# Row sums of two masked attentions: 0/1 matmuls replaced by GpSimd and VectorE sums whose inverse is turned by four matmuls

## The chip, the cores and the metric

One core of a Trainium2 chip runs the whole program. The metric is device time in microseconds (us); lower is better. The engines are TensorE (PE; PEld is its weight load), VectorE (DVE), ScalarE (ACT), GpSimd (POOL) and SyncE (SP, which here issues DMAs). Each engine runs its own instructions strictly in program order and waits on semaphores that the others raise.

## What is computed

The reference is a four-layer decoder of 128 sequences with 64 tokens of 128 features. Each layer is a gated cross attention on a context and then a gated feed-forward. The attentions (16 heads of 8 features) matter here. In layers 1 and 2 (counted from 0) they are masked:

```python
scores = jnp.einsum('bhqd,bhkd->bhqk', qh, kh) * scale
scores = jnp.where(mask == 0, jnp.float32(-1000000000.0), scores)
probs = jax.nn.softmax(scores, axis=-1)
attn = jnp.einsum('bhqk,bhkd->bhqd', probs, vh)
...
x = x + jnp.tanh(g_xattn[n]) * (concat @ Wo.T + bo)
```

The softmax's denominator, the sum of a row's 64 exponentials for each of 16 heads and each token, is what the change computes in another way.

## The kernel before

The 8192 tokens are 64 tiles of 128 (two sequences each), and four tiles are a chunk, so an attention has 16 chunks. The four attentions and the feed-forwards between them are stages with a barrier between each two. Attentions 0 to 2 are written as a function `attention(lay)` on each engine, with a `turn(i, u)` for chunk u that goes over the four tiles s = 0 to 3; attention 3 has a function of its own. `ahead(u, s, n)` is the tile n places further on. The order of work is written out by hand, engine by engine.

A tile goes through these steps. TensorE's `scores` (L1085; the mask's matmuls are L1103, the products L1108) fills psS, the one buffer for scores, which holds one tile's 16 x 64 scores for 128 tokens. VectorE's `shift` (L1546) takes each row's maximum (L1553), subtracts it and writes to one of two buffers `sc` in SBUF (L1555), which frees psS. ScalarE's `exps` (L760) takes the exponential in place (L762). TensorE's `p_turn` (L1112) turns the tile by eight transposes (L1117) into psT, and ScalarE's `p_high` (L764, L768) copies that to SBUF as pT. TensorE's `weigh` (L1120) multiplies pT by the values into psO (L1131, sixteen matmuls) and by a matrix of zeros and ones into psY (L1137, eight matmuls); the latter gives each row sum, repeated for the eight features of its head and already turned as psO is.

Once a chunk ScalarE's `inverse` (L770) reads the sums of four tiles from psY by a logarithm (L773) and an exponential of its negative (L775); VectorE's `normalise` (L1557, L1560) multiplies psO by it, which frees psO for the next chunk. TensorE's `out_proj` (L1151, L1158) projects the chunk one turn later, and VectorE's `x_update` (L1562, L1566) adds it to the residual.

In the same turn the chunk after next is normed: VectorE's `ln_stats` (L1523; L1525, L1529) at s=1, then GpSimd's `ln` (L467; L470 and the power L472), then VectorE's `ln_apply` (L1532, L1540) at s=2, then TensorE's `ln_t` (L1044) and ScalarE's `xt` (L700, L711) at s=3. In layer 1 GpSimd's `y_sum` (L513, L517) and VectorE's `combine` (L1574, L1578) bring in the result of the expert stage ahead of it, and GpSimd's `x_bias` (L505, L510) adds a bias to the residual; in layer 2 VectorE's `masks` (L1569, L1572) prepares the next chunk's mask instead. A chunk u computes the norm of chunk u+2 only up to u = 14.

VectorE's order in a turn is: at s=0 the shift of tile (u,2), the combine and the update (or the update and the masks); at s=1 the shift of (u,3) and the statistics; at s=2 the shift of (u+1,0) and the application; at s=3 the shift of (u+1,1); then the normalisation. ScalarE's order at each s is `p_high` of the next tile and `exps` of the one after, with `q_out` at s=1 and `xt` at s=3 ahead of them, and with `v_out` at s=0 and `k_out` at s=2 behind; then `inverse`.

Of the kernel before, what the change touches and what calls it, by code (L numbers as in the profile page):

```python
# [16 lines left out]
P = 128  # L17
# [24 lines left out]
RSTEPS = {1: 13}  # L42
REXP = {1: (7,)}
QUSES = [5, 3, 3, 3]
ATT = [0, 1, 3, 5]
FFP = {1: 2, 2: 4}

# [14 lines left out]
def program(nc, a, out):  # L62
# [4 lines left out]
    with ExitStack() as ctx:  # L67
        def sb(name, shape, dt=F32):
            return ctx.enter_context(nc.sbuf_tensor(name, shape, dt))
# [6 lines left out]
        def sem(name):  # L76
            sems[name] = ctx.enter_context(nc.semaphore(name))
            return sems[name]
# [29 lines left out]
        aT = sb("aT", [P, CW])  # L108
        rden = sb("rden", [P, CW])
        mx = sb("mx", [P, H])  # L110
        ident = sb("ident", [P, P])
        cosk = sb("cosk", [P, SEQ])
        sink = sb("sink", [P, SEQ])
# [82 lines left out]
        s_ps, s_max, s_sub, p_ok, t_ps, pt_ok, pv_ps, rd_ok, at_sb = map(  # L196
            sem, ("s_ps", "s_max", "s_sub", "p_ok", "t_ps", "pt_ok", "pv_ps", "rd_ok", "at_sb"))
        s_go, ln_d = map(sem, ("s_go", "ln_d"))
        bv_ok, gb_ps, gb_ok, x_b, y_ps, x_up = map(sem, ("bv_ok", "gb_ps", "gb_ok", "x_b", "y_ps", "x_up"))
        m_ok, b2_ps, b2_ok = map(sem, ("m_ok", "b2_ps", "b2_ok"))  # L200
        x_g = sem("x_g")
# [3 lines left out]
        MO = {}  # L205
        for n in (0, 3):
            MO[n] = {k: sem(f"m_{k}{n}") for k in (
                "mv", "ve", "rstd", "xn", "xt_ps", "xt_sb", "r_ps", "seq", "exp", "rank_ps", "sc_done",
                "cnt_ps", "tab", "t_ps", "t_sb", "up_ps", "act_ok", "h_ok", "dn_ps", "y_ok",
                "row", "y2", "b_ok", "c_ok", "lg", "rk", "nrm")}  # L210
            for k in range(WBUF):
                MO[n][f"xl{k}"] = sem(f"m_xl{k}_{n}")
                MO[n][f"wl{k}"] = sem(f"m_wl{k}_{n}")
                MO[n][f"ys{k}"] = sem(f"m_ys{k}_{n}")
            for k in range(4):
                MO[n][f"sd{k}"] = sem(f"m_sd{k}_{n}")
                MO[n][f"yi{k}"] = sem(f"m_yi{k}_{n}")
        su_ps, su_act, su_h, sd_ps, su_x = map(sem, ("su_ps", "su_act", "su_h", "sd_ps", "su_x"))
        zero_done, pad_done = map(sem, ("zero_done", "pad_done"))
        q8_ok, q16_ok, f_ps, f16_ok, fb_ok, x_f = map(sem, ("q8_ok", "q16_ok", "f_ps", "f16_ok", "fb_ok", "x_f"))  # L220
# [33 lines left out]

        def qbase(lay):
            return NP * sum(QUSES[:lay]) + (lay + 1 if lay else 0)

        def ahead(u, s, by):

# [176 lines left out]
        def _(pool):  # L436
# [76 lines left out]
            def y_sum(i, u):  # L513
# [3 lines left out]
                e.tensor_tensor(yin[u % 2][:, :, 0, :], yin[u % 2][:, :, 0, :], yin[u % 2][:, :, 1, :], ALU.add)\  # L517
                    .then_inc(m["y2"], 1)

            def attention(lay):  # L520
                if lay == 0:
                    rope_k(None, 0)
                if lay == 1:
                    y_sum(None, 0)
                    y_sum(None, 1)
                ln(ATT[lay], None, 0)
                if lay == 0:
                    rope_v(None, 0)
                    rope_k(None, 1)
                ln(ATT[lay], None, 1)  # L530
                if lay != 2:
                    e.wait_ge(gb_ok, lay - lay // 3 + 1)

                def turn(i, u):
                    if lay == 0:
                        rope_v(i, u + 1)
                    if lay == 1 and u + 2 < CHUNKS:
                        y_sum(i, u + 2)
                    if i is not None or u + 2 <= CHUNKS:
                        ln(ATT[lay], i, u + 2)  # L540
                    x_bias(lay, i, u)
                    if lay == 0:
                        rope_k(i, u + 2)

                turn(None, 0)
                turn(None, 1)
                with e.Fori(0, (CHUNKS - 4) // 2) as i:
                    turn(i, 2)
                    turn(i, 3)
                turn(None, CHUNKS - 2)  # L550
                turn(None, CHUNKS - 1)
# [141 lines left out]
        def _(act):  # L693
# [74 lines left out]
                e.activation(pT[:, s % 2, :], psT[:, :], ACT.Copy).then_inc(pt_ok, 1)  # L768

            def inverse(lay, i, u):  # L770
                e.wait_ge(pv_ps, val(i, u, LT, K0 + lay * TILES + LT))
                e.wait_ge(at_sb, val(i, u, 1, K0 + lay * CHUNKS))
                e.activation(rden[:, :], psY[:, :], ACT.Ln).then_inc(ln_d, 1)  # L773
                e.wait_ge(ln_d, val(i, u, 1, lay * CHUNKS + 1))
                e.activation(rden[:, :], rden[:, :], ACT.Exp, scale=-1.0).then_inc(rd_ok, 1)  # L775

            def bias_out(lay):

# [8 lines left out]
            def attention(lay):  # L787
                e.preload_act_table_set("natural_log_exp_and_others")
                bias_out(lay)
                k_out(lay, None, 0)  # L790
                v_out(lay, None, 0)
                xt(ATT[lay], None, 0)
                q_out(lay, None, 0)
                k_out(lay, None, 1)
                xt(ATT[lay], None, 1)
                exps(lay, None, 0, 0)
                exps(lay, None, 0, 1)
                p_high(lay, None, 0, 0)

                def turn(i, u):  # L800
                    for s in range(LT):
                        if s == 1:
                            q_out(lay, i, u + 1)
                        if s == 3 and (i is not None or u + 2 <= CHUNKS):
                            xt(ATT[lay], i, u + 2)
                        p_high(lay, i, *ahead(u, s, 1))
                        exps(lay, i, *ahead(u, s, 2))
                        if s == 0:
                            v_out(lay, i, u + 1)
                        if s == 2:  # L810
                            k_out(lay, i, u + 2)
                    inverse(lay, i, u)

                turn(None, 0)
                turn(None, 1)
                with e.Fori(0, (CHUNKS - 4) // 2) as i:
                    turn(i, 2)
                    turn(i, 3)
                turn(None, CHUNKS - 2)
                turn(None, CHUNKS - 1)  # L820
# [218 lines left out]
        def _(pe):  # L1039
# [80 lines left out]
            def weigh(lay, i, u, s):  # L1120

                b = u % 2
                if s == 0:
                    v_ready(e, lay, i, u)
                    e.wait_ge(at_sb, val(i, u, 1, lay * CHUNKS + K0))
                e.wait_ge(pt_ok, val(i, u, LT, lay * NT + s + 1 + K0))
                for half in range(2):
                    for hi in range(2):
                        for c in range(4):
                            at = (c + 4 * hi) * P + 64 * half  # L1130
                            e.matmul(psO[32 * c:32 * c + 32, s * P + 64 * half:s * P + 64 * half + 64],  # L1131
                                     v2[:, b, 2 * s + half, 64 * c + 16 * hi:64 * c + 16 * hi + 32],
                                     pT[:, s % 2, at:at + 64], start=(hi == 0), stop=(hi == 1))
                for hi in range(2):
                    for c in range(4):
                        at = (c + 4 * hi) * P
                        m = e.matmul(psY[32 * c:32 * c + 32, s * P:(s + 1) * P], ones2[:, hi, :], pT[:, s % 2, at:at + P],  # L1137
                                     start=(hi == 0), stop=(hi == 1))
                m.then_inc(pv_ps, 1)

            def bias_row(lay):

# [18 lines left out]
            def attention(lay):  # L1161
# [12 lines left out]
                def turn(i, u):  # L1174
                    for s in range(LT):
# [4 lines left out]
                            ln_t(ATT[lay], i, u + 2)  # L1180
                        p_turn(lay, i, *ahead(u, s, 1))
                        weigh(lay, i, u, s)
                        if s == 0:
                            v_proj(lay, i, u + 1)
                        if s == 2:
# [302 lines left out]
        def _(dve):  # L1488
# [57 lines left out]
            def shift(lay, i, u, s):  # L1546

                n = val(i, u, LT, lay * NS + s + 1)
                e.wait_ge(s_ps, val(i, u, LT, K0 + lay * NS + s + 1))

                e.wait_ge(t_ps, val(i, u, LT, K0 + lay * NT + s - 1))
                src = v3(psS[:, :], H)
                e.tensor_reduce(mx[:, :], src, AX, ALU.max).then_inc(s_max, 1)  # L1553
                e.wait_ge(s_max, n)
                e.tensor_tensor(sc[:, s % 2], src, over_keys(mx[:, :]), ALU.subtract).then_inc(s_sub, 1)  # L1555

            def normalise(lay, i, u):  # L1557
                e.wait_ge(rd_ok, val(i, u, 1, lay * CHUNKS + 1))
                e.wait_ge(y_ps, val(i, u, 1, K0 + lay * CHUNKS))
                e.tensor_tensor(aT[:, :], psO[:, :], rden[:, :], ALU.mult).then_inc(at_sb, 1)  # L1560

            def x_update(lay, i, u):  # L1562
# [25 lines left out]
            def attention(lay):  # L1588
# [10 lines left out]
                ln(ATT[lay], None, 1)  # L1599
                for s in range(2):  # L1600
                    shift(lay, None, 0, s)

                def turn(i, u):
                    more = i is not None or u + 2 <= CHUNKS
                    for s in range(LT):
# [11 lines left out]
                            ln_stats(i, u + 2)  # L1617
                        if s == 2 and more:
                            ln_apply(ATT[lay], i, u + 2)
                    normalise(lay, i, u)  # L1620

                turn(None, 0)
# [625 lines left out]
```

## Time and profile before

| what | value |
|---|---|
| time, median of 3 runs | 3193.7 us (3193.41 to 3201.14) |
| time of the profiled execution | 3217.96 us |
| its span | 3216.0 us |
| PE busy | 2493.2 us (78%) |
| DVE busy | 1569.8 us (49%) |
| ACT busy | 1382.4 us (43%) |
| POOL busy | 980.2 us (30%) |

The profile is of one execution, which took longer than the median run. The span is the time from its first instruction to its last; 1.96 us of its own time lie around that. Busy shares are means over all stages. The two masked attentions lie at about 1071 to 1390 us and 1925 to 2227 us of the span. In a timeline each line is a run of equal instructions: start, length, engine, line and operation, what is written and read, and in brackets how long the engine had idled and whose result ended that. A line of the windows gives a stretch, its length, the busy us (and instructions) of PE, PEld, DVE, ACT and POOL, the granted TensorE clock as a share of full speed, the DMA engines' busy share and GB/s.

### The profile page before, as it was taken

What the parts mean: (1) busy time and instruction counts of PE and PEld (TensorE: products, weight loads), DVE (VectorE), ACT (ScalarE), POOL (GpSimd) and SP (SyncE); (2) the same over time, 40 slices, a digit from 0 to 9 for tenths busy, and PEclk for the clock granted to TensorE, in tenths of its full rate; (3) what the DMA queues carried; (4) which work ended last, traced back from release to release, by engine and by line L of the source; (5) the groups of instructions that cost most, each with busy time, mean ns of one, the idle gap of its engine ahead of it and who ended that gap; (6) DMA issues with size and microseconds to landing.
All of it is one profiled execution on the core that took longest, in us unless ns stands there. A gap on an engine that the chain in (4) does not pass through costs nothing. (4 is left out here: it accounts for less than half of the span.)

```text
span 3216.0 us, 74899 instructions
## 1 busy us (share of the span) xinstructions
PE 2493.2 (78%) x28202; PEld 1778.3 (55%) x28202; DVE 1569.8 (49%) x4283; ACT 1382.4 (43%) x1992; POOL 980.2 (30%) x1052
## 2 busy tenths in 40 slices
PE   4888855529999699989999969997248888268883
PEld 2555533318888355557777745554125555157773
DVE  3555544424444477732222227776757888422332
ACT  2555533313332366644545526664026655134441
POOL 4444436643444111200000000000111255724444
PEclk9999986659999799989999979999569999589997
DMA  3010101125665222100000001111001111156666
GB/s 101 22 22 23 22 15 41 38 72 178 198 194 172 90 55 54 49 11 0 0 0 0 0 26 41 44 41 34 0 24 28 38 47 50 51 157 191 193 189 218
DMA packets 143776, 219.56 MB, mean 68 GB/s; under 512 B 27178, under 2 KB 94514, under 8 KB 143027
## 3 DMA queue, kind: packets, MB, share of 16 engines
q1 hardware_dynamic: 96930, 90.25, 10.9%
q10 hardware_dynamic: 29232, 90.37, 8.9%
q0 software_dynamic: 17408, 36.21, 3.3%
q8 instruction: 128, 2.10, 0.3%
q14 instruction: 78, 0.63, 0.1%
HBM read 157.48 MB, written 43.61 MB: 63 GB/s over the span
## 5 line engine op out<-in xcount | busy, mean ns | idle before, releaser
L1553 DVE TENSOR_REDUCE mx<-psS 128x16 f32<-128x1024 f32 x264 | 322.7, 1222 | 295.4 <-PE psS L1108 287.2
L662 POOL DMA_INDIRECT yg<-ysb,yidx x288 | 280.2, 973 | 414.9 <-DVE ysb L2017 190.4
L768 ACT ACTIVATE work<-psT 128x1024 f32<-128x1024 f32 x260 | 266.5, 1025 | 210.1 <-PE psT L1117 207.8
L470 POOL TENSOR_TENSOR ve<-mv,eps 128x4 f32<-128x4 f32 x102 | 20.5, 201 | 1099.8 <-DVE mv L1529 1097.6
L762 ACT ACTIVATE work<-work 128x1024 f32<-128x1024 f32 x264 | 278.7, 1056 | 143.5 <-DVE work L1555 135.2
L1555 DVE TENSOR_TENSOR work<-psS,mx 128x1024 f32<-128x1024 f32 x264 | 323.3, 1225 | 9.0
L1117 PEld LDWEIGHTS psT<-ident,work 128*128 128x128 f32 x2080 | 237.2, 144 | 144.4 <-issue 91.2
L1108 PE MATMUL psS<-kexp,qT 64*64 64x512 f32 x2112 | 293.9, 628 | 29.8 <-DMA kexp<-kT 18.5
L1117 PE MATMUL psT<-ident,work 128*128 128x128 f32 x2080 | 284.7, 281 | 2.5 <-ACT work L768 1.8
L1393 PEld LDWEIGHTS psY<-w_ffn,work 128*128 128x128 f32 x2016 | 247.6, 192 | 9.3 <-DVE work L1988 1.2
L1393 PE MATMUL psY<-w_ffn,work 128*128 128x128 f32 x2016 | 248.4, 275 | 1.7 <-DVE ysb L2011 1.0
L1131 PE MATMUL psO<-work,v 128*32 128x64 f32 x8192 | 170.1, 223 | 8.4 <-issue 7.8
L1137 PE MATMUL psY<-work,ones 128*32 128x128 f32 x4096 | 165.4, 274 | 4.6 <-issue 4.5
L1443 PEld LDWEIGHTS psO<-w_ffn,work 128*128 128x128 f32 x1024 | 131.3, 192 | 60.5 <-issue 49.7
L1443 PEld LDWEIGHTS psY<-w_ffn,work 128*128 128x128 f32 x1024 | 131.9, 192 | 53.5 <-issue 53.5
L1131 PEld LDWEIGHTS psO<-work,v 128*32 128x32 f32 x8192 | 128.3, 110 | 53.8 <-issue 45.9
L626 POOL DMA_INDIRECT xg<-gio,posi x128 | 125.7, 982 | 101.0 <-DVE gio L1879 61.6
L1057 PE MATMUL psX<-ident,xn 128*128 128x128 f32 x408 | 76.4, 318 | 103.1 <-DVE xn L1540 103.1
L1540 DVE TENSOR_SCALAR xn<-x_sb,mv,rstd 128x128 f32 (+1 forms) x408 | 120.6, 361 | 66.1 <-POOL rstd L472 60.7
L1358 PE MATMUL psX<-ident,xin 128*128 128x128 f32 x288 | 56.2, 277 | 113.7 <-DMA xin<-xg 112.9
L1443 PE MATMUL psO<-w_ffn,work 128*128 128x128 f32 x1024 | 133.2, 276 | 4.2 <-ACT work L901 4.2
L1057 PEld LDWEIGHTS psX<-ident,xn 128*128 128x128 f32 x408 | 52.1, 160 | 149.5 <-DVE xn L1540 82.3
(278 smaller groups left out, 4614.4 us busy)
## 6 DMA issues: line engine op xcount, KB each, us to landing
w_ffn<-in_wmoe ACTq DMA_DIRECT2D x72, 578.0 KB
w_ffn<-in_wmoe ACTq DMA_DIRECT2D x72, 576.0 KB
ctxT<-in_ctxT SPq DMA_DIRECT2D x76, 256.0 KB, 2.8
xin<-xg SPq DMA_DIRECT2D x144, 132.0 KB
kexp<-kT SPq DMA_DIRECT2D x1152, 16.0 KB
gio<-yg SPq DMA_DIRECT2D x16, 512.0 KB, 4.1
work<-yg SPq DMA_DIRECT2D x16, 512.0 KB, 6.4
yg<-ysb,yidx POOLq DMA_INDIRECT x288
```

Of the source, the lines that this page charges most:

```text
L662: e.indirect_dma_start(out=yg, out_offset=bass.IndirectOffsetOnAxis(ap=yidx[:, b, t:t + 1], axis=0), in_=ysb[:, b, t, :], in_offset=None, ...
L762: e.activation(sc[:, s % 2], sc[:, s % 2], ACT.Exp).then_inc(p_ok, 1)
L768: e.activation(pT[:, s % 2, :], psT[:, :], ACT.Copy).then_inc(pt_ok, 1)
L1057: m = e.transpose(psX[:, t * P:(t + 1) * P], xn[:, t, :], ident[:, :])
L1108: m = e.matmul(psS[64 * half:64 * half + 64, 512 * k:512 * k + 512], qT[64 * k:64 * k + 64, b, c:c + SEQ], kexp[64 * k:64 * k + 64, b, :, ...
L1117: m = e.transpose(psT[:, r * P:(r + 1) * P], sc[:, s % 2, 2 * r:2 * r + 2, :].rearrange("p a b -> p (a b)"), ident[:, :])
L1131: e.matmul(psO[32 * c:32 * c + 32, s * P + 64 * half:s * P + 64 * half + 64], v2[:, b, 2 * s + half, 64 * c + 16 * hi:64 * c + 16 * hi + 3 ...
L1137: m = e.matmul(psY[32 * c:32 * c + 32, s * P:(s + 1) * P], ones2[:, hi, :], pT[:, s % 2, at:at + P], start=(hi == 0), stop=(hi == 1))
L1393: mm = e.matmul(psY[:, t * D:(t + 1) * D], mh[:, b, k * SLOT + t * P:k * SLOT + (t + 1) * P], w[:, d0 + k * D:d0 + (k + 1) * D], start=(k ...
L1443: m = e.matmul(y[:, t * D:(t + 1) * D], hbuf[:, n % 4, t * P:(t + 1) * P], w_ffn[:, 2048 + hb * D:2048 + (hb + 1) * D], start=(hb == 0 and ...
L1553: e.tensor_reduce(mx[:, :], src, AX, ALU.max).then_inc(s_max, 1)
L1555: e.tensor_tensor(sc[:, s % 2], src, over_keys(mx[:, :]), ALU.subtract).then_inc(s_sub, 1)
```

## The change

In layers 1 and 2 (`SUMS`) the 0/1 matmuls of `weigh` are left out. Instead GpSimd's `halve` adds the two halves of each head's 64 exponentials (128 x 512 results in one of two buffers `hsum`), and VectorE's `sums` reduces those to 16 sums a token (`den`). Once a chunk ScalarE's `reciprocals` takes the logarithm of the 64 sums of a token (four tiles) and the exponential of the negative, each written eight times (`rec`, 128 x 512). TensorE's `turn_rec` turns them by four matmuls into psY, and ScalarE's `inverse` becomes a copy from psY. The new calls are put into the turns of all four engines as the diff shows. Semaphores that no longer fit in number are dropped elsewhere without moving work; the lines for that are cut below.

```diff
--- before.py
+++ after.py
@@ -42,6 +42,7 @@
 RSTEPS = {1: 13}
 REXP = {1: (7,)}
 QUSES = [5, 3, 3, 3]
+SUMS = (1,2)
 ATT = [0, 1, 3, 5]
 FFP = {1: 2, 2: 4}
 
@@ -108,6 +109,9 @@
         aT = sb("aT", [P, CW])
         rden = sb("rden", [P, CW])
         mx = sb("mx", [P, H])
+        den = sb("den", [P, LT, H])
+        hsum = sb("hsum", [P, 2, H, SEQ // 2])
+        rec = sb("rec", [P, LT, H, DH])
         ident = sb("ident", [P, P])
         cosk = sb("cosk", [P, SEQ])
         sink = sb("sink", [P, SEQ])
@@ -196,6 +200,8 @@
         s_ps, s_max, s_sub, p_ok, t_ps, pt_ok, pv_ps, rd_ok, at_sb = map(
             sem, ("s_ps", "s_max", "s_sub", "p_ok", "t_ps", "pt_ok", "pv_ps", "rd_ok", "at_sb"))
         s_go, ln_d = map(sem, ("s_go", "ln_d"))
+        den_ok, rec_ok, rec_t = map(sem, ("den_ok", "rec_ok", "rec_t"))
+        half_ok = sem("half_ok")
         bv_ok, gb_ps, gb_ok, x_b, y_ps, x_up = map(sem, ("bv_ok", "gb_ps", "gb_ok", "x_b", "y_ps", "x_up"))
         m_ok, b2_ps, b2_ok = map(sem, ("m_ok", "b2_ps", "b2_ok"))
         x_g = sem("x_g")
...
@@ -254,6 +261,10 @@
 
         def qbase(lay):
             return NP * sum(QUSES[:lay]) + (lay + 1 if lay else 0)
+
+        def sum_base(lay):
+
+            return CHUNKS * sum(n in SUMS for n in range(lay))
 
         def ahead(u, s, by):
 
@@ -517,6 +528,13 @@
                 e.tensor_tensor(yin[u % 2][:, :, 0, :], yin[u % 2][:, :, 0, :], yin[u % 2][:, :, 1, :], ALU.add)\
                     .then_inc(m["y2"], 1)
 
+            def halve(lay, i, u, s):
+                e.wait_ge(p_ok, val(i, u, LT, lay * NS + s + 1))
+                if i is not None or LT * u + s >= 2 or sum_base(lay) > 0:
+                    e.wait_ge(den_ok, val(i, u, LT, LT * sum_base(lay) + s - 1))
+                e.tensor_tensor(hsum[:, s % 2], sc[:, s % 2, :, 0:SEQ // 2], sc[:, s % 2, :, SEQ // 2:SEQ], ALU.add)\
+                    .then_inc(half_ok, 1)
+
             def attention(lay):
                 if lay == 0:
                     rope_k(None, 0)
@@ -530,15 +548,25 @@
                 ln(ATT[lay], None, 1)
                 if lay != 2:
                     e.wait_ge(gb_ok, lay - lay // 3 + 1)
+                if lay in SUMS:
+                    halve(lay, None, 0, 0)
 
                 def turn(i, u):
                     if lay == 0:
                         rope_v(i, u + 1)
+                    if lay in SUMS:
+                        halve(lay, i, *ahead(u, 0, 1))
                     if lay == 1 and u + 2 < CHUNKS:
                         y_sum(i, u + 2)
                     if i is not None or u + 2 <= CHUNKS:
                         ln(ATT[lay], i, u + 2)
+                    if lay in SUMS:
+                        halve(lay, i, *ahead(u, 1, 1))
                     x_bias(lay, i, u)
+                    if lay in SUMS:
+                        halve(lay, i, *ahead(u, 2, 1))
+                        if i is not None or u + 1 < CHUNKS:
+                            halve(lay, i, *ahead(u, 3, 1))
                     if lay == 0:
                         rope_k(i, u + 2)
 
@@ -768,11 +796,26 @@
                 e.activation(pT[:, s % 2, :], psT[:, :], ACT.Copy).then_inc(pt_ok, 1)
 
             def inverse(lay, i, u):
+                if lay in SUMS:
+                    e.wait_ge(rec_t, val(i, u, 1, sum_base(lay) + 1))
+                    e.wait_ge(at_sb, val(i, u, 1, K0 + lay * CHUNKS))
+                    e.activation(rden[:, :], psY[:, :], ACT.Copy).then_inc(rd_ok, 1)
+                    return
                 e.wait_ge(pv_ps, val(i, u, LT, K0 + lay * TILES + LT))
                 e.wait_ge(at_sb, val(i, u, 1, K0 + lay * CHUNKS))
                 e.activation(rden[:, :], psY[:, :], ACT.Ln).then_inc(ln_d, 1)
                 e.wait_ge(ln_d, val(i, u, 1, lay * CHUNKS + 1))
                 e.activation(rden[:, :], rden[:, :], ACT.Exp, scale=-1.0).then_inc(rd_ok, 1)
+
+            def reciprocals(lay, i, u):
+                e.wait_ge(den_ok, val(i, u, LT, LT * (sum_base(lay) + 1)))
+                e.activation(den[:, :, :], den[:, :, :], ACT.Ln).then_inc(ln_d, 1)
+                e.wait_ge(ln_d, val(i, u, 1, lay * CHUNKS + 1))
+                if i is not None or u > 0 or sum_base(lay) > 0:
+                    e.wait_ge(rec_t, val(i, u, 1, sum_base(lay)))
+                e.activation(rec[:, :, :, :].rearrange("p t h d -> p (t h) d"),
+                             den[:, :, :].rearrange("p t (h b) -> p (t h) b", b=1).broadcast_to([P, LT * H, DH]),
+                             ACT.Exp, scale=-1.0).then_inc(rec_ok, 1)
 
             def bias_out(lay):
 
@@ -803,6 +846,8 @@
                             q_out(lay, i, u + 1)
                         if s == 3 and (i is not None or u + 2 <= CHUNKS):
                             xt(ATT[lay], i, u + 2)
+                        if s == 3 and lay in SUMS:
+                            reciprocals(lay, i, u)
                         p_high(lay, i, *ahead(u, s, 1))
                         exps(lay, i, *ahead(u, s, 2))
                         if s == 0:
@@ -1128,15 +1173,22 @@
                     for hi in range(2):
                         for c in range(4):
                             at = (c + 4 * hi) * P + 64 * half
-                            e.matmul(psO[32 * c:32 * c + 32, s * P + 64 * half:s * P + 64 * half + 64],
-                                     v2[:, b, 2 * s + half, 64 * c + 16 * hi:64 * c + 16 * hi + 32],
-                                     pT[:, s % 2, at:at + 64], start=(hi == 0), stop=(hi == 1))
-                for hi in range(2):
+                            m = e.matmul(psO[32 * c:32 * c + 32, s * P + 64 * half:s * P + 64 * half + 64],
+                                         v2[:, b, 2 * s + half, 64 * c + 16 * hi:64 * c + 16 * hi + 32],
+                                         pT[:, s % 2, at:at + 64], start=(hi == 0), stop=(hi == 1))
+                for hi in range(0 if lay in SUMS else 2):
                     for c in range(4):
                         at = (c + 4 * hi) * P
                         m = e.matmul(psY[32 * c:32 * c + 32, s * P:(s + 1) * P], ones2[:, hi, :], pT[:, s % 2, at:at + P],
                                      start=(hi == 0), stop=(hi == 1))
                 m.then_inc(pv_ps, 1)
+
+            def turn_rec(lay, i, u):
+                e.wait_ge(rec_ok, val(i, u, 1, sum_base(lay) + 1))
+                e.wait_ge(at_sb, val(i, u, 1, lay * CHUNKS + K0))
+                for t in range(LT):
+                    m = e.matmul(psY[:, t * P:(t + 1) * P], rec[:, t, :, :].rearrange("p h d -> p (h d)"), ident[:, :], start=True, stop=True)
+                m.then_inc(rec_t, 1)
 
             def bias_row(lay):
 
@@ -1180,6 +1232,8 @@
                             ln_t(ATT[lay], i, u + 2)
                         p_turn(lay, i, *ahead(u, s, 1))
                         weigh(lay, i, u, s)
+                        if s == 3 and lay in SUMS:
+                            turn_rec(lay, i, u)
                         if s == 0:
                             v_proj(lay, i, u + 1)
                         if s == 2:
@@ -1549,14 +1603,25 @@
                 e.wait_ge(s_ps, val(i, u, LT, K0 + lay * NS + s + 1))
 
                 e.wait_ge(t_ps, val(i, u, LT, K0 + lay * NT + s - 1))
+                if lay in SUMS and (i is not None or LT * u + s >= 2):
+                    e.wait_ge(half_ok, val(i, u, LT, LT * sum_base(lay) + s - 1))
                 src = v3(psS[:, :], H)
                 e.tensor_reduce(mx[:, :], src, AX, ALU.max).then_inc(s_max, 1)
                 e.wait_ge(s_max, n)
                 e.tensor_tensor(sc[:, s % 2], src, over_keys(mx[:, :]), ALU.subtract).then_inc(s_sub, 1)
 
+            def sums(lay, i, u, s):
+                e.wait_ge(half_ok, val(i, u, LT, LT * sum_base(lay) + s + 1))
+                if s == 0 and (i is not None or u > 0 or sum_base(lay) > 0):
+                    e.wait_ge(rec_ok, val(i, u, 1, sum_base(lay)))
+                e.tensor_reduce(den[:, s, :].rearrange("p (c h j) -> p h c j", c=4, h=2),
+                                hsum[:, s % 2].rearrange("p (h c j) k -> p h c j k", h=2, c=4), AX, ALU.add).then_inc(den_ok, 1)
+
             def normalise(lay, i, u):
+                e.wait_ge(y_ps, val(i, u, 1, K0 + lay * CHUNKS))
+                if lay in SUMS:
+                    e.wait_ge(pv_ps, val(i, u, LT, K0 + lay * TILES + LT))
                 e.wait_ge(rd_ok, val(i, u, 1, lay * CHUNKS + 1))
-                e.wait_ge(y_ps, val(i, u, 1, K0 + lay * CHUNKS))
                 e.tensor_tensor(aT[:, :], psO[:, :], rden[:, :], ALU.mult).then_inc(at_sb, 1)
 
             def x_update(lay, i, u):
@@ -1599,6 +1664,8 @@
                 ln(ATT[lay], None, 1)
                 for s in range(2):
                     shift(lay, None, 0, s)
+                if lay in SUMS:
+                    sums(lay, None, 0, 0)
 
                 def turn(i, u):
                     more = i is not None or u + 2 <= CHUNKS
@@ -1617,6 +1684,8 @@
                             ln_stats(i, u + 2)
                         if s == 2 and more:
                             ln_apply(ATT[lay], i, u + 2)
+                        if lay in SUMS and (i is not None or s < 3 or u + 1 < CHUNKS):
+                            sums(lay, i, *ahead(u, s, 1))
                     normalise(lay, i, u)
 
                 turn(None, 0)
```

## Rows read from the trace of the kernel before

**Rows 1.** Windows: 40 us of attention 0, then the two masked stages.

```profile
160.00:200.00 40.00, 33.93 (x557) 20.61 (x546) 23.54 (x41) 20.49 (x26) 18.84 (x17) 0.91 0.11 25
...
1085.00:1385.00 300.00, 276.78 (x5014) 173.71 (x5013) 214.12 (x348) 191.03 (x233) 55.86 (x60) 0.99 0.21 59
1925.00:2220.00 295.00, 275.90 (x4921) 172.32 (x4918) 210.63 (x351) 186.71 (x232) 18.13 (x30) 0.99 0.17 41
```

**Rows 2.** Timeline of a chunk of masked layer 1, VectorE.

```profile
1205.11 0.69 DVE L1560 TENSOR_TENSOR aT<-psO,rden 128x512 f32<-128x512 f32 x1 [2.27 <-ACT rden L775]
...
1205.71 1.22 DVE L1553 TENSOR_REDUCE mx<-psS 128x16 f32<-128x1024 f32 x1
...
1206.96 1.23 DVE L1555 TENSOR_TENSOR work<-psS,mx 128x1024 f32<-128x1024 f32 x1
...
1208.70 0.75 DVE L1566 SCALAR_TENSOR_TENSOR x_sb<-psX,tg,x_sb 128x512 f32 x1
...
1212.16 0.86 DVE L1525 BATCH_NORM_STATS2 st<-x_sb 128x6 f32 x4
...
1214.80 1.23 DVE L1553 TENSOR_REDUCE mx<-psS 128x16 f32<-128x1024 f32 x1 [1.33 <-PE psS L1108]
...
1223.77 0.69 DVE L1560 TENSOR_TENSOR aT<-psO,rden 128x512 f32<-128x512 f32 x1 [2.27 <-ACT rden L775]
```

**Rows 3.** Timeline of a chunk of masked layer 2, VectorE.

```profile
2100.43 0.69 DVE L1560 TENSOR_TENSOR aT<-psO,rden 128x512 f32<-128x512 f32 x1 [2.36 <-ACT rden L775]
...
2104.09 0.42 DVE L1572 TENSOR_SCALAR negm<-m_int 128x512 bf16<-128x512 int32 x1
...
2119.18 0.69 DVE L1560 TENSOR_TENSOR aT<-psO,rden 128x512 f32<-128x512 f32 x1 [2.36 <-ACT rden L775]
```

**Rows 4.** Timeline of the same chunk of layer 1, TensorE.

```profile
1206.46 0.62 PE L1137 MATMUL psY<-work,ones 128*32 128x128 f32 x16
...
1217.67 0.41 PE L1103 MATMUL psS<-negm,ident 64*64 64x512 bf16 x4
...
1217.91 1.03 PE L1108 MATMUL psS<-kexp,qT 64*64 64x512 f32 x8
...
1221.35 1.16 PE L1158 MATMUL psX<-w_att,aT 128*128 128x128 f32 x8
```

**Rows 5.** Timeline of the same chunk, GpSimd.

```profile
1213.55 0.20 POOL L470 TENSOR_TENSOR ve<-mv,eps 128x4 f32<-128x4 f32 x1 [14.97 <-DVE mv L1529]
...
1213.84 1.02 POOL L472 TENSOR_TENSOR rstd<-ve,mhalf 128x4 f32<-128x4 f32 x1
...
1214.83 1.27 POOL L510 TENSOR_TENSOR x_sb<-x_sb,gbo 128x512 f32 x1
...
1216.66 1.27 POOL L517 TENSOR_TENSOR gio<-gio 128x512 f32<-128x512 f32 x1 [0.56 <-DMA gio<-yg]
```

**Rows 6.** Timeline, the layer norm's application in this chunk and the next.

```profile
1217.20 1.57 DVE L1540 TENSOR_SCALAR xn<-x_sb,mv,rstd 128x128 f32 x4
...
1235.78 1.11 DVE L1540 TENSOR_SCALAR xn<-x_sb,mv,rstd 128x128 f32 x4
```

**Rows 7.** Groups by line, VectorE, 430 to 1000 us (busy us, mean ns | idle).

```profile
L1943 DVE TENSOR_REDUCE eb<-work 128x72 f32<-128x576 f32 x1 | 0.8, 754 | 0.0
```

**Rows 8.** Timeline of the same chunk of layer 1, ScalarE.

```profile
1219.64 0.60 ACT L711 ACTIVATE xT<-psX 128x512 f32<-128x512 f32 x1 [0.68 <-PE psX L1057]
...
1220.43 1.03 ACT L768 ACTIVATE work<-psT 128x1024 f32<-128x1024 f32 x1 [0.20 <-PE psT L1117]
...
1221.53 1.06 ACT L762 ACTIVATE work<-work 128x1024 f32<-128x1024 f32 x1
...
1222.50 0.58 ACT L773 ACTIVATE rden<-psY 128x512 f32<-128x512 f32 x1
...
1223.11 0.63 ACT L775 ACTIVATE rden<-rden 128x512 f32<-128x512 f32 x1
```

**Rows 9.** Groups by line, ScalarE, 2400 to 2770 us.

```profile
L841 ACT ACTIVATE mlg<-mlg 128x64 f32<-128x64 f32 x8 | 2.0, 244 | 2.1 <-issue 2.1
```

More of the change, by code:

```diff
@@ L207, in program @@
             MO[n] = {k: sem(f"m_{k}{n}") for k in (
-                "mv", "ve", "rstd", "xn", "xt_ps", "xt_sb", "r_ps", "seq", "exp", "rank_ps", "sc_done",
+                "mv", "ve", "rstd", "xn", "xt_ps", "xt_sb", "r_ps", "seq", "exp", "rank_ps",
                 "cnt_ps", "tab", "t_ps", "t_sb", "up_ps", "act_ok", "h_ok", "dn_ps", "y_ok",
-                "row", "y2", "b_ok", "c_ok", "lg", "rk", "nrm")}
+                "row", "y2", "c_ok") + (("sc_done",) if n == 0 else ("lg", "rk", "b_ok"))}
             for k in range(WBUF):
@@ L214, in program @@
                 MO[n][f"ys{k}"] = sem(f"m_ys{k}_{n}")
-            for k in range(4):
-                MO[n][f"sd{k}"] = sem(f"m_sd{k}_{n}")
+            for k in range(2 if n == 0 else 4):
                 MO[n][f"yi{k}"] = sem(f"m_yi{k}_{n}")
+        for k in range(4):
+            MO[3][f"sd{k}"] = sem(f"m_sd{k}_3")
         su_ps, su_act, su_h, sd_ps, su_x = map(sem, ("su_ps", "su_act", "su_h", "sd_ps", "su_x"))
```

## The prediction, made before the changed kernel was run

> **What bounds the kernel now.** I read the windows of the two masked stages first. The reader is to see TensorE busy 276.8 of 300 us in the first and 275.9 of 295 us in the second at a granted clock of 0.99, VectorE busy 214.1 and 210.6 us, and GpSimd almost empty: 55.9 and 18.1 us [rows 1]. So TensorE has some 6 to 8% of slack and VectorE some 29%. Then I read one chunk of four tiles instruction by instruction. From one normalisation (L1560, 1205.11) to the next (1223.77) it takes 18.66 us [rows 2]; in the second masked stage it takes 18.75 us (2100.43 to 2119.18) [rows 3]. VectorE's slack is in a few waits, and the largest are that for the inverse (2.27 us at 1223.77) and that for scores (1.33 us at 1214.80) [rows 2]. The question is therefore not only how much work VectorE gets but in which order it waits for it, because every engine runs its instructions in program order.
>
> **Part 1: TensorE.** The eight 0/1 matmuls of a tile (L1137) take 0.62 us [rows 4]; four tiles make 2.48 us a chunk removed. The four matmuls that turn the inverse (turn_rec) have the form of the output projection L1158, 1.16 us [rows 4]. Net: 2.48 - 1.16 = 1.32 us less a chunk, over 32 chunks 42 us. That is the whole gain, and it counts only while TensorE sets the pace.
>
> **Part 2: VectorE's own work.** VectorE starts an instruction about 0.09 us before the end shown of the one ahead (1205.11 + 0.69 against 1205.71), so I count durations less 0.09. A shift (L1553 and L1555, 1205.71 to 1208.19) is then 2.40 us, the normalisation 0.60, the combine and the residual update some 1.25 (1208.19 to 1209.45), the statistics from 1212.16 to GpSimd's answer at 1213.55 are 1.39 with the handover of 0.07 [rows 2, 5], the layer norm's application is 1.11 when nothing disturbs it [rows 6], 1.02 counted. The new row sum reads 128x512. The nearest row is a reduction of 128x576 at 0.754 us [rows 7]; scaled by its elements that is 0.67 us, as the 128x512 L1560 has 0.69 [rows 2]. I take 0.69, that is 0.60 counted; the ends are 0.67 and 0.75. Own work of a chunk: 4 x 2.40 + 4 x 0.60 + 0.60 + 1.25 + 1.02 + 1.32 = 16.19 us. By itself this would still fit into 18.66 - 1.32 = 17.34 us.
>
> **Part 3: the wait that the order makes.** At s=1 VectorE issues the statistics of chunk u+2 and, right behind them, the row sum of tile (u,2). That sum waits for GpSimd's halving of (u,2). In GpSimd's turn this halving stands behind ln(u+2), and ln(u+2) waits for exactly those statistics. So in each chunk VectorE stands still while GpSimd does the two small steps and one halving: 0.29 us (1213.55 to 1213.84), 0.99 us (to 1214.83), then a halving. A halving is a 128x512 operation from SBUF; L510 and L517 of that size take 1.27 us [rows 5]. With handovers of 0.07 at both ends VectorE idles 0.07 + 0.29 + 0.99 + 1.27 + 0.07 = 2.69 us. The halving reads runs of 32 of 64 elements, which no row of GpSimd shows; I bound it by 0.69 (what VectorE needs for that width) and 2.54 (twice the row), and take 1.27, the row of its own engine and size. Queued behind this row sum on VectorE is shift(u+1,0), and for that wait its exponential on ScalarE and scores(u+1,1) on TensorE.
>
> **Part 4: the rest of the chunk**, counted from the start of that row sum, with 0.1 us per handover to or from TensorE (an estimate). VectorE: row sum to 0.60, shift(u+1,0) to 3.00 (its end 3.08), application to 4.02, row sum (u,3) to 4.62. TensorE has long been waiting and runs scores(u+1,1) from 3.2, for 1.27 us (1217.67 to 1218.94) [rows 4], so shift(u+1,1) runs from 4.62 to 7.02 and row sum (u+1,0) to 7.62. ScalarE starts the copy of the turned chunk 0.70 us after those scores (1218.94 to 1219.64) [rows 4, 8], at 5.17, for 0.60. Behind it comes the new reciprocals: a logarithm of 128x64, as the 0.244 us of L841 [rows 9], and an exponential into 128x512, as the 0.63 us of L775 [rows 8]; they end at 6.70. Its input is repeated eightfold, which no row shows; the ends are 0.58 (L773) and 1.06 (L762, twice as wide). Then come p_high 1.02 and exps 1.06, to 8.78, and the copy that takes the old logarithm's place, 0.58 (L773) [rows 8], to 9.36. VectorE's normalisation waits from 7.62 to 9.40: 1.78 us. TensorE does turn_rec from 6.8, and behind it the projection, to 9.04, and scores(u+1,2) to 10.31; shift(u+1,2) starts at 10.4, a wait of 0.40. Then 2.40 + 1.25 + 0.60 + 2.40 + 1.39, and the stall again: the loop closes at 21.06 us = 16.19 + 2.69 + 1.78 + 0.40.
>
> The other new edges cost nothing here. In stage 1 y_sum now queues behind a halving on GpSimd: that halving follows an exponential that ends at 8.78, so y_sum ends near 11.4, before the combine asks for it at 12.8; without that cover its 1.27 us would be added. The third to fifth halvings of a turn run under shifts of 2.4 us. The shift's new wait for a halving is implied by the row sum ahead of it. Dropped semaphores and swapped waits move no work, and no DMA or queue of SyncE is touched.
>
> **Sum.** Stage 1: 21.06 - 18.66 = 2.40 us a chunk. In stage 2 the combine is absent, and the mask operation (0.42 us, L1572) [rows 3] stands with the update: 0.65 + 0.33 in place of 1.25, loop 20.79, 2.04 us a chunk. The 15 chunks of each stage that still compute statistics give 15 x (2.40 + 2.04) = 66.6 us; the last of each has none and keeps the gain of 1.32. Net +64 us. The profiled execution would go from 3217.96 to 3282 us; it stood 24 us above the median of the runs, and I put the same 64 us on that: 3193.7 + 64 = 3258 us.
>
> **A rule weighed.** With y_sum (L517, from 1216.66) beside it the application of the layer norm took 1.57 us, and 1.11 us in the next chunk, almost alone [rows 5, 6]. In my schedule GpSimd is idle during it: the halving of (u,3) ends at about 2.5 and the next cannot start before 4.2. The Trainium skill (SBUF — State Buffer, "Who interferes with whom") says that a VectorE instruction in a two-port mode and a GpSimd one exclude each other for their whole length, and that a reduction never collides; the trace agrees for the former, and no row shows the latter. Were they to collide in every chunk, 0.46 x 30 = 14 us more, 3272 us.
>
> **Rivals.** (a) TensorE keeps setting the pace: the sum is then the gain alone, 3193.7 - 42 = 3152 us. For it speaks that VectorE's own 16.19 us lie below 17.34. Against it: that leaves room for 1.15 us of waits, and the stall behind the statistics alone is 2.69; it decides only if VectorE's row sum did not wait for GpSimd's ln in front of its halving, and both programs have that order. 6%. (b) The waits for the inverse (1.78 + 0.40) vanish, since halving and row sums let ScalarE run ahead: loop 18.88 and 18.61 us, together about +1 us less 3 for the last chunks, 3192 us; with half of them left, 3225 us. For it speaks that ScalarE is busy only 191 of 300 us in stage 1 [rows 1]; against it that its five instructions from 5.17 to 9.36 stand without a gap. 12%, of which 5% within the bound of no change. (c) The halving is slow or GpSimd and VectorE exclude each other: 14 us more as above, or 38 more (1.27 x 30) with a halving of twice the row, 3272 to 3296 us. 10%. (d) TensorE's clock falls because TensorE now waits. In attention 0 TensorE was busy 33.9 of 40 us and was granted 0.91 of full speed [rows 1], that is mostly the 2.4 GHz level. Here it would be busy (17.2 - 1.3) / 21.06 = 75%. With a mean grant of 0.8 its 5.5 us on the path (two scores, a turn, turn_rec and projection) would grow by 1.4 us a chunk: +41 us, 3299 us. [...] 4%. That the change doesn't take the sums off TensorE is no case: the loop over them is empty in both stages.
>
> **How the numbers follow.** The forecast, 3235 to 3285 us, has 68%. A measurement of this kernel can tell about 0.3%, 10 us. Faster by more: (a), 6%. Within: 5% of (b). Slower: 89%. The range reaches down into (b) and up over (c): 3205 to 3300 us. It leaves out (a), the nearer part of (b) and what (d) could bring beyond it, some 15%.
>
> **What would show it.** Right: VectorE idle about 2.6 us ahead of one row sum a chunk with GpSimd's halving as releaser; normalisations that still wait near 1.8 us for ScalarE's rden; TensorE busy about 75 to 80% in the masked stages; chunks of about 21 us; the unmasked stages unchanged. Wrong: chunks near 17.4 us with TensorE still over 90% busy, or halvings far from 1.27 us, row sums far from 0.69 us, or a granted clock well under 0.99 in these stages.

## The result and the profile after

The changed kernel takes 3257.0 us (median of four runs, 3249.9 to 3261.0) against 3197.4 us before: ratio 1.0187, 95% interval 1.0169 to 1.0204, 60 us slower. 3258 us were predicted. The profiled execution took 3249.9 us, its span is 3248.1 us. It is the shortest of its four, while the one of before was some 20 us above its median. In attention 3, whose code is the same, four of the profiled before's chunks take 23.5 to 24.4 us, and no chunk there is above 21.4 in the profile of after. So I compare loops and stages, not the two spans.

The timeline of VectorE and GpSimd in one chunk of masked layer 1 after the change, around the statistics (start, length, line; halvings are L535, row sums L1617, the shift L1609 and L1611, the application L1594, the normalisation L1625):

```profile
1229.11 0.69 DVE L1625 TENSOR_TENSOR aT<-psO,rden 128x512 f32<-128x512 f32 x1 [1.37 <-ACT rden L802]
...
1236.76 0.86 DVE L1579 BATCH_NORM_STATS2 st<-x_sb 128x6 f32 x4
...
1237.69 0.38 DVE L1583 BATCH_NORM_AGGREGATE mv<-st 128x2 f32<-128x6 f32 x4
...
1238.15 0.20 POOL L481 TENSOR_TENSOR ve<-mv,eps 128x4 f32<-128x4 f32 x1 [6.88 <-DVE mv L1583]
1238.43 1.02 POOL L483 TENSOR_TENSOR rstd<-ve,mhalf 128x4 f32<-128x4 f32 x1
...
1239.42 1.29 POOL L535 TENSOR_TENSOR hsum<-work 128x512 f32<-128x512 f32 x1
...
1240.74 0.69 DVE L1617 TENSOR_REDUCE den<-hsum 128x16 f32<-128x512 f32 x1 [2.67 <-POOL hsum L535]
1241.35 1.22 DVE L1609 TENSOR_REDUCE mx<-psS 128x16 f32<-128x1024 f32 x1
...
1243.74 1.11 DVE L1594 TENSOR_SCALAR xn<-x_sb,mv,rstd 128x128 f32 x4
...
1243.97 0.41 PE L1148 MATMUL psS<-negm,ident 64*64 64x512 bf16 x4 [2.35 <-DVE work L1611]
...
1249.64 0.69 DVE L1625 TENSOR_TENSOR aT<-psO,rden 128x512 f32<-128x512 f32 x1 [1.21 <-ACT rden L802]
```

Read it from the statistics down. GpSimd answers them at 1238.15, does its two steps, then the halving, and only then does VectorE's row sum start, 2.67 us after the last VectorE instruction. The shift and TensorE's next scores (idle 2.35 us) queue behind it. The shift ahead of the application waited 1.33 us for scores before [rows 2] and finds them ready now; a short wait for scores, 0.31 or 0.49 us a chunk, is left behind the normalisation. The chunk takes 20.53 us here, and 20.86 us from 1208.25 to 1229.11: 20.69 on average against 18.66 [rows 2].

VectorE's waits over the whole of that stage (us in total, times, longest):

```profile
DVE den L1617 <- POOL hsum L535: 40.0, 15, 2.7
DVE aT L1625 <- ACT rden L802: 16.8, 12, 1.7
DVE mx L1609 <- PE psS L1153: 11.7, 21, 1.6
...
DVE aT L1625 <- PE psX L1210: 7.5, 3, 2.5
```

The stall comes exactly 15 times, once for each chunk that still computes statistics. In masked layer 2 the view shows the same 40.0 us over 15 of them. The windows of the two stages, to be held against [rows 1], and below them two stretches of layer 1 with different clocks:

```profile
1085.00:1400.00 315.00, 259.50 (x3823) 163.63 (x3825) 236.67 (x398) 177.84 (x233) 128.20 (x118) 0.95 0.18 47
1960.00:2275.00 315.00, 262.94 (x4081) 165.81 (x4083) 243.78 (x411) 184.27 (x246) 95.63 (x91) 0.99 0.16 39
```

```profile
1187.72:1229.11 41.39, 34.07 (x536) 21.50 (x532) 32.23 (x55) 24.36 (x32) 17.43 (x17) 1.00 0.20 51
1249.64:1338.07 88.43, 74.23 (x1064) 46.98 (x1060) 64.83 (x108) 49.16 (x64) 34.80 (x33) 0.92 0.18 48
```

TensorE's busy share falls from 92 and 94% to 82 and 83%; GpSimd's rises to 41 and 30%. In the second stretch of layer 1 four chunks take 22.1 us each, at a granted clock of 0.92 in place of 1.00. The last line of the waits belongs to such chunks: in three of them the normalisation waited up to 2.5 us for TensorE's projection of the chunk ahead (psX L1210).

From the first normalisation to the last, masked layer 1 grew from 281.9 us (1110.0 to 1391.9) to 315.1 (1105.6 to 1420.7), and layer 2 from 283.5 (1949.3 to 2232.8, so the stages of the kernel before end a little later than the 1390 and 2227 us given above) to 305.5: together 55 of the 60 us. One of the 15 stalls of each layer lies ahead of its first normalisation.

### The profile page after: what moved, and what is told of

It is laid out like the page before. It is cut to its first block and busy times, and to the rows that moved or that the text cites. A ratio compares the mean times of both kernels' runs of the same rounds, so it can differ in the third digit from the quotient of the medians.

```text
span 3248.1 us, 72149 instructions
## 1 busy us (share of the span) xinstructions
PE 2467.1 (76%) x26410; PEld 1768.7 (54%) x26410; DVE 1641.5 (51%) x4411; ACT 1377.9 (42%) x2024; POOL 1139.7 (35%) x1180
## 5 line engine op out<-in xcount | busy, mean ns | idle before, releaser
L1609 DVE TENSOR_REDUCE mx<-psS 128x16 f32<-128x1024 f32 x264 | 322.1, 1220 | 210.1 <-PE psS L1153 209.3
L1611 DVE TENSOR_TENSOR work<-psS,mx 128x1024 f32<-128x1024 f32 x264 | 323.3, 1225 | 9.1
L535 POOL TENSOR_TENSOR hsum<-work 128x512 f32<-128x512 f32 x128 | 163.2, 1280 | 217.7 <-ACT work L790 217.7
L1594 DVE TENSOR_SCALAR xn<-x_sb,mv,rstd 128x128 f32 (+1 forms) x408 | 117.6, 352 | 66.3 <-POOL rstd L483 60.8
```

The costliest lines, as they stand in the source:

```text
L535: e.tensor_tensor(hsum[:, s % 2], sc[:, s % 2, :, 0:SEQ // 2], sc[:, s % 2, :, SEQ // 2:SEQ], ALU.add)\
```

## The experiments

All ratios are to the kernel before, run on the same chip. The theory is the stall of the prediction's part 3; its main rival is that VectorE's own new work is the loss and the stall only stands where another wait would.

**e1_halve_first.**

```diff
+                    if lay in SUMS:
+                        halve(lay, i, *ahead(u, 1, 1))
                     if i is not None or u + 2 <= CHUNKS:
                         ln(ATT[lay], i, u + 2)
-                    if lay in SUMS:
-                        halve(lay, i, *ahead(u, 1, 1))
                     x_bias(lay, i, u)
```

> The changed kernel with one swap on GpSimd: in a turn the halving of tile (u,2) stands ahead of the layer norm's two steps for chunk u+2, no longer behind them. Stall theory: VectorE's 2.67 us a chunk before the row sum of (u,2) vanish, the loop falls from 20.7 to about 18.1 us (own work 16.2, wait for the inverse 1.3 to 1.8, for scores some tenths), so 30 x 2.5 = 75 us less than the changed kernel: about 3182 us, anything from 3170 to 3205. Work theory (VectorE's own row sums, 4 x 0.68 us a chunk, are the loss): the time stays near 3257 us, under 15 us less, because another wait takes the stall's place.

Measured: 3183.8 us, ratio 0.9967 (0.9952 to 0.9982). One swap gives back some 70 us (1.0187 to 0.9967) and turns the change into a small gain, 0.3%. VectorE's waits in layer 1 no longer hold the line of the stall; all that is left of waits for a halving is 1.7 us ahead of four shifts. The two largest:

```profile
DVE aT L1625 <- ACT rden L802: 18.6, 16, 1.7
DVE mx L1609 <- PE psS L1153: 11.0, 25, 1.6
```

The loop in layer 1 alternates between 18.48 and 19.24 us, which the theory did not say. The timeline shows why:

```profile
1197.15 1.29 POOL L535 TENSOR_TENSOR hsum<-work 128x512 f32<-128x512 f32 x1
...
1197.59 2.67 DVE L1594 TENSOR_SCALAR xn<-x_sb,mv,rstd 128x128 f32 x4
...
1198.92 1.26 POOL L535 TENSOR_TENSOR hsum<-work 128x512 f32<-128x512 f32 x1 [0.48 <-ACT work L790]
```

The application now meets two halvings and takes 2.67 us in place of 1.11 [rows 6]; in other chunks 1.55. Its mean per instruction in the stage is 518 ns, against 340 in the changed kernel. So the loops gained less than the 2.5 us a chunk that the theory gave: 1.8 us in layer 1 and 2.1 in layer 2 (18.35 on average, from 20.5), 60 us over the 30 chunks. Some 9 us more come from the changed kernel's slow chunks, which are absent here (the grant is 1.00 in the windows of both stages). That the time fell so close to 3182 us is in part luck.

**e2_bias_first**, the opposite dose: more GpSimd work in front of the halving.

```diff
+                    x_bias(lay, i, u)
                     if lay in SUMS:
                         halve(lay, i, *ahead(u, 1, 1))
-                    x_bias(lay, i, u)
```

> The changed kernel with x_bias of chunk u moved ahead of the halving of (u,2) on GpSimd; only masked layer 1 has x_bias. Stall theory: the stall in layer 1 grows by the 1.27 us of x_bias, 15 x 1.27 = 19 us more, about 3276 us, and the row sum's idle line shows about 3.9 us a chunk there and still 2.67 in layer 2. Work theory: GpSimd is idle a third of the stage, so its order changes nothing, 3257 us within 5.

Measured: 3280.3 us, ratio 1.0258 (1.0235 to 1.0282), 23 us more than the changed kernel. The row sum's group in layer 1 (busy, mean ns, idle before it), then that of layer 2:

```profile
L1617 DVE TENSOR_REDUCE den<-hsum 128x16 f32<-128x512 f32 x63 | 42.9, 680 | 58.7 <-POOL hsum L535 58.3
```

```profile
L1617 DVE TENSOR_REDUCE den<-hsum 128x16 f32<-128x512 f32 x63 | 42.8, 679 | 40.0 <-POOL hsum L535 40.0
```

58.3 / 15 = 3.89 us a chunk, as expected, and 2.67 in layer 2, which has no x_bias. (GpSimd is idle 59% of layer 1 in the changed kernel, not a third of it; its order counts all the same.) From 1150 to 1360 us the granted clock was 0.93, against 0.97 in the changed kernel. That may be the 4 us above the 19; no run separates it.

**e4_vector_alone.**

```diff
-                e.tensor_tensor(hsum[:, s % 2], sc[:, s % 2, :, 0:SEQ // 2], sc[:, s % 2, :, SEQ // 2:SEQ], ALU.add)\
-                    .then_inc(half_ok, 1)
+                return
...
-                e.wait_ge(half_ok, val(i, u, LT, LT * sum_base(lay) + s + 1))
+                e.wait_ge(p_ok, val(i, u, LT, lay * NS + s + 1))
...
-                                hsum[:, s % 2].rearrange("p (h c j) k -> p h c j k", h=2, c=4), AX, ALU.add).then_inc(den_ok, 1)
+                                sc[:, s % 2].rearrange("p (h c j) k -> p h c j k", h=2, c=4), AX, ALU.add).then_inc(den_ok, 1)
```

> The changed kernel without GpSimd's halving: VectorE reduces the whole 128x1024 tile. Its row sum grows from 0.68 to about 1.22 us, 2.16 us a chunk more, and it no longer waits for GpSimd. Stall theory: 2.67 less 2.16 a chunk, about 15 us less than the changed kernel, 3242 us. Work theory: 32 x 2.16 = 69 us more, about 3326 us.

Measured: 3197.7 us, ratio 1.0005 (0.9992 to 1.0018), the same as before and 59 us less than the changed kernel. Both expectations missed, the work theory by 128 us and mine by 44. VectorE's row sum took 1.21 us as assumed, but the loop in layer 1 is 19.27 us, 1.4 less than the changed kernel's where I had 0.5:

```profile
1187.88 0.69 DVE L1621 TENSOR_TENSOR aT<-psO,rden 128x512 f32<-128x512 f32 x1 [0.48 <-ACT rden L798]
```

The longer row sum of (u+1,0) stands where VectorE waited for the inverse anyway (1.21 to 1.37 us, now 0.48), so some 0.8 us of the 2.16 cost nothing, and the wait for scores behind the normalisation (0.31 or 0.49 us) is gone too. The clock is 1.00 in the windows of both stages, and the slow chunks of the changed kernel are absent. So more VectorE work was cheaper than a wait of VectorE for GpSimd.

**e3_no_01, e7_short_inverse and e6_no01_short_inverse** ask what TensorE's part was worth in the kernel before.

```diff
...
-                for hi in range(2):
+                for hi in range(0 if lay in (1, 2) else 2):
```

> The kernel before without the 0/1 matmuls of the two masked attentions and without anything in their place: the row sums are left out there, and the inverse is 1 (its two ScalarE instructions stay, as a copy and an exponential of zero). It measures what TensorE's part of the change is worth alone. If TensorE sets the pace: up to 2.48 us a chunk, less what its waits take back, about 2.0 x 32 = 64 us less than before, 3133 us. If the stage is paced by the chain of scores and shifts instead, under 15 us less.

```diff
+                if lay in (1, 2):
+                    e.sem_inc(ln_d, 1)
+                    e.activation(rden[:, :], psY[:, :], ACT.Exp, scale=0.0).then_inc(rd_ok, 1)
+                    return
```

> The kernel before with its 0/1 matmuls kept and only the inverse of the masked attentions made by one ScalarE instruction (an exponential of zero; the division by the row sum is left out). If the inverse's chain alone paces the loop before: 20 us less than before, 3177 us. If TensorE alone does: 3197 us. If the two take turns in one chunk, each alone gives a part: 5 to 15 us less.

> The kernel e3_no_01 (no row sums in the masked attentions) with the inverse made by one ScalarE instruction in place of two there (an exponential of zero, so still 1). Chain theory: the loop before is paced by inverse, normalisation, shift and scores, and the 0/1 matmuls stood beside that; the inverse 0.6 us shorter gives 32 x 0.6 = 20 us less than e3, about 3163 us. TensorE theory (e3's small gain is all that TensorE can use): 3183 us, within 4.

Measured: e3 3183.2 us, ratio 0.9955 (0.9939 to 0.9972); e7 3179.2 us, 0.9948 (0.9930 to 0.9967); e6, both edits together, 3169.1 us, 0.9933 (0.9911 to 0.9955), 21 us by the ratio. Leaving out all the 0/1 matmuls gave 14 us; shortening the inverse by one instruction of 0.6 us gave 17 us with every matmul kept. Neither theory of e6 holds alone: it came between the two.

How much TensorE time did e3 take out? Less than the 2.48 us a chunk of the durations, because these instructions overlap as the trace shows them. One tile before, then one in e3:

```profile
1205.99 0.65 PE L1131 MATMUL psO<-work,v 128*32 128x64 f32 x32
1206.46 0.62 PE L1137 MATMUL psY<-work,ones 128*32 128x128 f32 x16
1207.01 1.15 PE L1076 MATMUL psQ<-w_att,ctxT 128*64 128x64 f32 x32
```

```profile
1217.76 0.65 PE L1131 MATMUL psO<-work,v 128*32 128x64 f32 x32 [0.16 <-DVE aT L1560]
1218.34 1.15 PE L1076 MATMUL psQ<-w_att,ctxT 128*64 128x64 f32 x32
```

The next instruction starts 1.02 us after the multiplication by the values before, and 0.58 us in e3. So a tile's 0/1 matmuls hold TensorE for 0.44 us: 1.76 us a chunk, 56 us in all, of which 14 came back as time. TensorE's waits in layer 1 before, and in e3:

```profile
PE psQ L1083 <- ACT v L749: 12.7, 16, 0.9
...
PE psS L1103 <- DVE work L1555: 2.5, 14, 0.3
```

```profile
PE psQ L1083 <- ACT v L749: 12.5, 15, 0.9
PE psS L1103 <- DVE work L1555: 11.7, 16, 0.7
...
PE psT L1117 <- ACT work L762: 4.3, 14, 0.4
```

In e3 most of the freed time comes back as waits: those for VectorE's shift grow from 2.5 to 11.7 us, and a new one for ScalarE's exponential takes 4.3. A ring through inverse, normalisation, shift, scores and the next exponential closes almost as late as TensorE's work did, so a busy share of 92% did not mean that TensorE alone set the pace.

**e5_bias_early.**

```diff
                     if lay in SUMS:
+                        x_bias(lay, i, u)
                         halve(lay, i, *ahead(u, 0, 1))
...
+                    if lay in SUMS:
+                        halve(lay, i, *ahead(u, 1, 1))
...
-                    if lay in SUMS:
-                        halve(lay, i, *ahead(u, 1, 1))
-                    x_bias(lay, i, u)
+                    if lay not in SUMS:
+                        x_bias(lay, i, u)
```

> The swap of e1_halve_first, and in masked layer 1 x_bias moved to the head of GpSimd's turn, so that the halving of (u,3) ends before VectorE applies the layer norm. Collision theory (the application grows from 1.11 to 1.55 or 2.67 us in e1 because GpSimd's halvings run beside it): the application is back at 1.1 us, layer 1's loop falls from 18.5 and 19.2 us in turn to about 18.2, some 10 us less than e1: 3174 us. If the application is slow for another reason: 3184 us, within 4 of e1.

Measured: 3177.7 us, ratio 0.9948 (0.9934 to 0.9962), against e1's 0.9967: 0.19%, 6 us. The two intervals overlap, so by the times alone the gain over e1 is not certain. The group of the application is:

```profile
L1596 DVE TENSOR_SCALAR xn<-x_sb,mv,rstd 128x128 f32 (+1 forms) x60 | 16.6, 340 | 0.0
```

340 ns each, as without collisions, and layer 1's loop alternates between 18.11 and 18.52 us, against 18.48 and 19.24 in e1. Layer 2's, where nothing was moved, is the same in both (18.11 and 18.59). So the loops show the gain that the times leave uncertain, and the collision theory holds.

**e8_reordered.**

```diff
+                        if s == 3 and lay in SUMS:
+                            reciprocals(lay, i, u)
                         if s == 3 and (i is not None or u + 2 <= CHUNKS):
                             xt(ATT[lay], i, u + 2)
+                        p_high(lay, i, *ahead(u, s, 1))
                         if s == 3 and lay in SUMS:
-                            reciprocals(lay, i, u)
-                        p_high(lay, i, *ahead(u, s, 1))
+                            inverse(lay, i, u)
                         exps(lay, i, *ahead(u, s, 2))
...
                         scores(lay, i, *ahead(u, s, 2))
+                        if lay in SUMS and s == 0 and (i is not None or u > 1):
+                            out_proj(lay, i, u - 2)
```

> e5_bias_early with the tail of a chunk reordered: ScalarE does the reciprocals ahead of the copy of the turned chunk and the copy of the inverse ahead of the exponential; TensorE projects a chunk after the next scores (two buffers for the normalised chunk). Chain theory: the normalisation starts about 0.5 us and the shift behind it about 0.9 us earlier, 32 x 0.9 = 29 us less than e5: about 3147 us. If TensorE's own work paces the loop by then: no more than 5 us less than e5.

Measured: 3167.4 us, ratio 0.9918 (0.9904 to 0.9933), 10 us less than e5: a third of what the chain theory gave, and twice what the other allowed, so neither holds as it stands. The edit also holds e5's moves, the second buffer for the normalised chunk and the waits that go with it; those lines are not shown. The loop is 18.03 us in layer 1 and 17.94 in layer 2, with TensorE busy for 208.1 of 220 us in layer 2, 95%. The normalisation's wait fell to 0.61 us, but VectorE now also waits for GpSimd's y_sum ahead of the combine:

```profile
1217.61 1.29 POOL L528 TENSOR_TENSOR gio<-gio 128x512 f32<-128x512 f32 x1
...
1219.04 0.69 DVE L1652 TENSOR_TENSOR x_sb<-x_sb,gio 128x512 f32 x1 [0.67 <-POOL gio L528]
```

That is the cover that the prediction named for y_sum, and here it is gone. Of the kernels that compute the row sums e8 is the fastest, 0.8% or 26 us below the kernel before.

## Why the prediction was right, and where it was not

The stall of part 3 is the result. It was put at 2.69 us and measured 2.67; the halving was put at 1.27 and took 1.28, with its runs of 32 of 64 elements costing nothing extra. e1 takes the stall away and with it the whole loss; e2 lengthens it, and the time follows; e4 gives VectorE more work without the stall, and the time falls.

The row sum was put at 0.69 us and took 0.68; the logarithm 0.244 and 0.247; the exponential with its eightfold input 0.63 and 0.63; the turn 1.16 and 1.16 us. The loop in layer 1 was put at 21.06 us and took 20.69 at full clock, in layer 2 20.79 and 20.5. The wait for scores behind the normalisation, put at 0.40 us, was 0.31 or 0.49. The term that was mis-sized is the wait for the inverse, 1.78 us in part 4, measured 1.21 to 1.37 at full clock. I had let ScalarE's instructions follow each other by their full lengths, but they overlap by about 0.1 us as VectorE's do (only the exponential behind the logarithm starts 0.03 us after its end). From the copy of the turned chunk to the end of the inverse's copy the prediction had 4.19 us; from 1245.86 to 1249.61 it took 3.75.

The forecast of +64 us against +60 owes something to offsetting errors. Shorter loops, 0.37 and 0.3 us a chunk, make it 10 us smaller. Layer 2's loop before was taken from one chunk, 18.75 us; its chunks alternate between 18.75 and 18.98, 18.87 on average, which makes it 2 us smaller again. In the profiled run seven chunks were 1.3 us longer than the others, 9 us in all: six of layer 1 (21.8 to 22.2 us, four of them in the stretch with a grant of 0.92) and one of layer 2 (21.76). That the absolute times, 3258 and 3257.0 us, agree to 1 us is luck besides: with one more run the median before is 3197.4 us, not the 3193.7 on which the forecast stood.

So rival (d) happened in part, next to the forecast, and the grant of 0.95 in layer 1's window is the one sign of being wrong that showed, weakly. Before that stretch the grant was 1.00, the 2.4 GHz level, and it fell about 1 us behind a TensorE wait of 2.27 us for the shift; the four transposes of a chunk's norm then took 1.05 us in place of 0.66. The same wait, 2.35 us a chunk earlier, was followed by no fall. In the orders without the stall (e1, e4, e5, e8) the windows of both stages show 1.00, and with the longer stall of e2 layer 1 shows less than the changed kernel; so in these stages the falls go with the stall, and what decides in which chunk they come stays open. The Trainium skill (TensorE: Matmul & The Clock Gate, "HAM oscillation") tells of TensorE falling back to the lower clock in a loop whose waits for DMA are longer than the 2.27 us here; no run shows that these shorter waits work in the same way.

Rival (a) and part 1 rested on a wrong price. Part 1 took TensorE's durations in full, 2.48 - 1.16 = 1.32 us a chunk. From start to start the 0/1 matmuls are 1.76 us and turn_rec 0.99 (1247.32 to 1248.31 in the changed kernel): 0.77 us, 25 us in all in place of 42. So TensorE's busy share fell only to 82 and 83%, not into the 75 to 80% that was named as a sign. And even the 25 us would not have come in full: e3 gets 14 us for leaving out 56. It did no harm because only the last chunk of each stage used this price, and those took 18.1 and 17.9 us, 0.6 and 1.5 less than before. Rival (b) fell short: the waits for the inverse did not vanish, but they were a quarter smaller than I had put them. Rival (c)'s slow halving is refuted at 1.28 us; its collision was absent in the changed kernel, as the schedule said (the application stayed at 1.11 us), and it came as soon as e1 moved the halvings.

## What to carry to other kernels

When an engine hands work to a second one and waits for it, look at what the second engine has queued ahead of that work. If anything there waits for the first engine's latest instruction, the pair runs in series once a loop, whatever the busy shares say. A loop in which one engine is over 90% busy can still be closed by a ring of waits; before pricing removed work on it, count that work from start to start, leave it out in one run and see what comes.

## What the runs showed of the hardware that was not expected

VectorE's tensor_scalar from SBUF to SBUF, four of 128x128 in 1.11 us, took 2.67 us when it met two of GpSimd's 128x512 additions: it finished only after both. VectorE's row sums beside the same additions stayed at 0.67 us. The Trainium skill (SBUF — State Buffer, "Who interferes with whom") states both, the exclusion for a two-port mode and that a reduction does not collide; the trace agrees with both, as far as the tensor_scalar was in such a mode, which no row shows. And TensorE's eight 0/1 matmuls a tile, shown as 0.62 us long, held it for 0.44 us and were worth only 14 us over 128 tiles, 0.11 us each.
